# Part of the nearest-neighbour scoring moved beside the second pass of the first product

## The edit

The 16 tiles of the last two groups are scored by quarters: quarter 3 for all 16 tiles, then quarter 2, 1 and 0. The first three of these rounds (48 scans) stand between the blocks of the second pass, in three stretches of its 81 slots; the fourth follows it. The rows of the second pass come in the order 0, 11, 10, ..., 1, its ring has three slots instead of four, and z work is set by a table of slots. The second product takes its groups in the order 6, 7, 0, ..., 5; its matmuls begin at scan 60 and still make up 36 steps by the end of the scores. The stationary operands are read from `zTh` and `zTl` without copies. The keys of the early scans lie in a part of `y1` and of `aggT`; the first group of the second product is copied to `aggT`, which was cleared and added to before.

```diff
+EARLY = 2
 HEAD_STEPS = 36
-FIRST_TILE = 10
+FIRST_SCAN = 60
...
-    R2 = 4
+    R2 = 3
...
+    order = list(range(NG - EARLY, NG)) + list(range(NG - EARLY))
+    early_tiles = range((NG - EARLY) * GT, NT)
+    scans = [(t, q) for q in reversed(range(NQ)) for t in early_tiles]
+    EARLY_SCANS = len(scans)
+    LATE_QUARTER = EARLY_SCANS - len(early_tiles)
+    scans += [(t, q) for t in range((NG - EARLY) * GT) for q in range(NQ)]
+    SCANS = len(scans)
+    group_ends = [LATE_QUARTER + (p + 1) * GT if p < EARLY else EARLY_SCANS + (p + 1 - EARLY) * GT * NQ
+                  for p in range(NG)]
+    final_q = [0 if e < EARLY_SCANS else NQ - 1 for e in range(SCANS)]
+
+    def units_by(w):
+        return max(0, (w + 1 - 2 * FIRST_SCAN) * HEAD * TPB // (2 * (SCANS - FIRST_SCAN)))
+
+    def chains_by(e):
+        return units_by(2 * e + 1) // (TPB * BPG)
...
+    rows2 = [0] + list(range(LONE - 1, 0, -1))
+    pass2 = [(i, ib, jb) for i, ib in enumerate(rows2) for jb in range(ib + KEEP + 1, NB)]
+    z_rows = list(range(LONE, NB)) + rows2
+    FULL = NB - LONE
+    row_end = {}
+    for m, (i, ib, jb) in enumerate(pass2):
+        row_end[i] = m
+
+    z_slot = []
+    for v in range(NB):
+        z_slot.append(max(z_slot[-1] + 3 if v else 0, row_end[v - FULL] + 1 if v >= FULL else 0))
+    SLOTS2 = z_slot[-1] + 3
+    quarter_rows = [max(z_rows.index(ib) for ib in range(q * TPB, (q + 1) * TPB)) + 1 for q in range(NQ)]
+    scan_slots = [(13, 28), (30, z_slot[quarter_rows[1] - 1] + 2), (53, SLOTS2 - 1)]
+    assert scan_slots[0][0] > z_slot[quarter_rows[3] - 1] + 1 and scan_slots[0][1] >= z_slot[quarter_rows[2] - 1] + 2
+
+    def scans_by(m):
+        n = 0
+        for first, last in scan_slots:
+            if m >= first:
+                n += len(early_tiles) * (min(m, last) - first + 1) // (last - first + 1)
+        return n
...
-        ps_rs, ps_z, ps_zt = (gb[:, k, :] for k in range(3))
+        ps_rs, ps_z, ps_zt = gb[:, 0, :], px[:, 0, :], px[:, 1, :]
...
+        early_keys = (y1[:, 0:QW], aggT[:, LONE * BLK:])
...
-        rows2 = [i // 2 + (i % 2) * (LONE // 2) for i in range(LONE)]
...
+        def keys_of(e):
+
+            return early_keys[e % 2] if e < EARLY_SCANS else keys[:, e % NQ, :]
+
+        def keys_held_by(e):
+
+            if e < EARLY_SCANS or e == EARLY_SCANS:
+                return e - 2
+            return e - NQ if e - NQ >= EARLY_SCANS else -1
...
@@ scalar
-            def stationary(t, par):
-                for dst, src in ((stat_h, zTh), (stat_l, zTl)):
-                    ins = act.activation(dst[:, par, :], src[:, ds(t * P, P)].bitcast(F32), ACT.Copy)
-                ins.then_inc(stat_ready, 1)
...
+            def seed(w):
+
+                e, h = divmod(w, 2)
+                q = scans[e][1]
+                if w < 2:
+                    act.wait_ge(bits_set, 1)
+                else:
+                    act.wait_ge(half_ready, w - 1)
+                act.wait_ge(sqb_done, quarter_rows[q])
+                cols = slice((2 * q + h) * HW, (2 * q + h + 1) * HW)
+                act.activation(gb[:, 2 * h:2 * h + 2, :].rearrange("p a b -> p (a b)"), sqb[:, cols], ACT.Copy
+                               ).then_inc(seeded, 1)
+
+            def take_scores(e):
+                for h in range(2):
+                    act.wait_ge(gram_ready, 2 * e + h + 1)
+                    if h == 0 and keys_held_by(e) >= 0:
+                        act.wait_ge(quarter_free, keys_held_by(e) + 1)
+                    act.activation(keys_of(e)[:, h * HW:(h + 1) * HW],
+                                   gb[:, 2 * h:2 * h + 2, :].rearrange("p a b -> p (a b)"),
                                    ACT.Copy).then_inc(half_ready, 1)
+                    if e + 1 < SCANS:
+                        seed(2 * (e + 1) + h)
...
+            for m in range(SLOTS2):
+                for v in range(NB):
+                    if m == z_slot[v] + 1:
+                        z_high(v)
+                    if m == z_slot[v] + 2:
+                        z_seed_row(v)
+                if m == scan_slots[0][0] - 1:
+                    seed(0)
+                    seed(1)
+                for e in range(scans_by(m - 1), scans_by(m)):
+                    take_scores(e)
+            for e in range(scans_by(SLOTS2), SCANS):
+                take_scores(e)
+                for p in range(NG - 1):
+                    if e == group_ends[p] + (2 if p == 0 else 3):
+                        exp_group(p)
...
@@ tensor
+            def score_half(e, h):
+
+                t, q = scans[e]
+                if h == 0 and (e == 0 or scans[e - 1][1] != q) and e <= LATE_QUARTER:
+                    pe.wait_ge(zl_done, quarter_rows[q])
+                pe.wait_ge(seeded, 2 * e + h + 1)
+                high, low = zTh[:, t * P:(t + 1) * P], zTl[:, t * P:(t + 1) * P]
+                for c in range(2):
+                    bank = gb[:, 2 * h + c, :]
+                    at = (4 * q + 2 * h + c) * BLK
+                    cols = slice(at, at + BLK)
+                    pe.matmul(bank, high, zTh[:, cols], start=False, stop=False, skip_group_check=True)
+                    pe.matmul(bank, high, zTl[:, cols], start=False, stop=False, skip_group_check=True)
+                    mm = pe.matmul(bank, low, zTh[:, cols], start=False, stop=True, skip_group_check=True)
+                mm.then_inc(gram_ready, 1)
...
+            for m in range(SLOTS2):
+                if m < len(pass2):
+                    i, ib, jb = pass2[m]
+                    first = jb == ib + KEEP + 1
+                    if first and i >= 1:
+                        pe.wait_ge(usum_ready, FULL + i - 1)
+                    pe.wait_ge(loaded[m % R2], 16 * (uses1(m % R2) + m // R2 + 1))
+                    for jt in range(TPB):
+                        mm = pe.matmul(pp[:, 0, i % 2, :], y1[:, (jb * TPB + jt) * D:(jb * TPB + jt + 1) * D],
+                                       ring2[:, m % R2, jt * BLK:(jt + 1) * BLK],
+                                       start=(first and jt == 0), stop=(jb == NB - 1 and jt == TPB - 1))
+                    mm.then_inc(p2_rows if jb == NB - 1 else p2_blocks, 1)
+                for v in range(NB):
+                    if m == z_slot[v]:
                         z_product(v)
-                    elif n == 1:
+                    if m == z_slot[v] + 1:
                         z_transpose(v)
-                    else:
+                    if m == z_slot[v] + 2:
                         z_squares(v)
-                else:
-                    v = FULL + i - 1
-                    most = NB - 1 - (ib + KEEP + 1)
-                    if k == 0:
-                        z_product(v)
-                    if k == min(1, most):
-                        z_transpose(v)
-                    if k == min(2, most):
-                        z_squares(v)
-            z_product(NB - 1)
-            z_transpose(NB - 1)
-            z_squares(NB - 1)
-
-
-            pe.wait_ge(zl_done, NB)
+                if m == scan_slots[0][0] - 2:
+                    pe.wait_ge(zl_done, 1)
+                    some = slice(LONE * BLK, (LONE + 1) * BLK)
+                    for k in range(4):
+                        mm = pe.matmul(gb[:, k, :], zTh[:, LONE * BLK:LONE * BLK + P], zTh[:, some],
+                                       start=True, stop=True)
+                    mm.then_inc(bits_set, 1)
+                for e in range(scans_by(m - 1), scans_by(m)):
+                    score_half(e, 0)
+                    score_half(e, 1)
...
+            for e in range(scans_by(SLOTS2), SCANS):
+                if e in table_at:
+                    in_table = table_at[e]
+                    odd_steps = units_by(2 * e - 1) // (2 * STEP_BLOCKS * TPB)
+                    pe.wait_ge(prod_free, 2 * IBS * (odd_steps + 1))
+                    x_w2(in_table, px)
+                for h in range(2):
+                    w = 2 * e + h
+                    score_half(e, h)
+                    for unit in range(units_by(w - 1), units_by(w)):
...
@@ vector
+            def sum_of_row(v):
+                ib = z_rows[v]
+                if v < FULL:
+                    if v:
+                        dve.wait_ge(z_ready, v)
+                    dve.tensor_copy(usum[:], banks1[ib % BANKS1]).then_inc(usum_ready, 1)
+                else:
+                    i = v - FULL
+                    dve.wait_ge(p2_rows, i + 1)
+                    cols = slice(ib * BLK, (ib + 1) * BLK)
+                    dve.tensor_tensor(aggT[:, cols], pp[:, 0, i % 2, :], aggT[:, cols], ALU.add).then_inc(usum_ready, 1)
...
+            def scan(e):
+
+                t, q = scans[e]
+                p, k = order.index(t // GT), t % GT
+                slot = (p % EARLY) * GT + k
+                best = cand[:, slot, q * TOP:(q + 1) * TOP]
+                final = q == final_q[e]
+
+                dve.wait_ge(half_ready, 2 * e + 2)
+                apart(dve)
```

(204 more changed lines are left out.)

195 lines of the change are left out of this document (61 added, 134 removed).

## What the kernel has to compute

```python
def _lap_mul(A, x):
    d = 1.0 / jnp.sqrt(jnp.sum(A, axis=-1))
    return d[:, None] * (A @ (d[:, None] * x))
z = _lap_mul(A, x) @ W1 + b1
z = jax.nn.leaky_relu(z, negative_slope=0.1)
sq = jnp.sum(z * z, axis=-1)
d2 = sq[:, None] + sq[None, :] - 2.0 * (z @ z.T)
d2 = jnp.maximum(d2, 0.0)
S = jnp.sqrt(d2 + 1e-10)
S = jnp.exp(-S / (2.0 * sigma))            # sigma = 1
order = jnp.argsort(-S, axis=-1)
ranks = jnp.argsort(order, axis=-1)
S = jnp.where(ranks < k, S, 0.0)           # k = 4
A2 = S + A
out = _lap_mul(A2, x) @ W2 + b2
...
x = _layernorm(x + out, axis=-1)
```

## Where the time went without the edit

| what | us |
|---|---|
| median of three runs (2900.4 to 2905.13) | 2900.62 |
| the profiled execution, its own time | 2904.36 |
| its span in the trace | 2902.2 |
| busy: TensorE / VectorE / ScalarE | 2630.5 / 2096.1 / 1168.9 |
| last run of blocks of the first pass, start and length | 817.69, 9.70 |
| last long run of blocks of the second pass, start and length | 1116.34, 17.33 |
| scans are seen at VectorE from 1,165 to 1,340 us | 37 |
| load of the last weights' input, at the end of the scores | 2458.8 |
| one seed / one copy of ScalarE (128x1024) | 1.03 / 1.02 |

### One profiled run, no edit

How to read it: one execution, slowest core, us unless ns; L and a number is a source line. 1 busy time by engine, 2 the same in 40 slices (tenths; PEclk the granted TensorE clock), 3 DMA queues, 4 the chain that set the end, 5 groups by cost and what they waited for, 6 DMA issues and landing times.

```text
span 2902.2 us, 22472 instructions
## 1 busy us (share of the span) xinstructions
PE 2630.5 (91%) x7780; PEld 1444.5 (50%) x7780; DVE 2096.1 (72%) x2312; ACT 1168.9 (40%) x1387; POOL 337.2 (12%) x348
## 2 busy tenths in 40 slices
PE   0468989999999998868999999999999999999997
PEld 0133434444444444545666666666666666444443
DVE  5888876666521112999999999999999999233276
ACT  0000000000000001988788888878888887000000
POOL 0000000000000000000000000000000000667760
PEclk9778999999999999999999999999999999999998
DMA  9999987877647774002344434444344443999995
GB/s 371 398 393 411 370 353 297 343 299 284 249 169 272 281 275 170 19 0 79 125 140 144 152 133 150 145 143 148 131 158 147 139 150 133 344 358 367 363 338 191
DMA packets 123164, 662.31 MB, mean 228 GB/s; under 512 B 14256, under 2 KB 39344, under 8 KB 47536
## 3 DMA queue, kind: packets, MB, share of 16 engines
q1 hardware_dynamic: 95776, 627.28, 56.9%
q0 software_dynamic: 9344, 20.99, 2.3%
q10 hardware_dynamic: 17936, 12.65, 1.5%
HBM read 652.48 MB, written 8.39 MB: 228 GB/s over the span
## 4 chain that ended last, share of the span: by engine, by line
PE 52%; issue 32%; DVE 8%; POOL 5%; ACT 2%; DMA 1%; POOLq 0%; DVEq 0%; ACTq 0%
PE pp L775 21%; PE pp L709 9%; PE gb L751 6%; PE gb L753 6%; PE gb L752 6%; POOL rows L496 5%; DVE cand L980 3%; DVE cand_at L985 3%; ACT y L562 1%; ACT gb L553 1%; PE pp L698 1%; PE gb L681 1%; PE pp L788 0%; PE pp L669 0%; DMA a_tail<-adjb 0%
## 5 line engine op out<-in xcount | busy, mean ns | idle before, releaser
L751 PE MATMUL gb<-zTh,stat_h 128*128 128x512 f32 x1024 | 579.3, 566 | 53.9 <-ACT gb L553 53.9
L980 DVE MAX8 cand<-y 128x8 f32<-128x2048 f32 x256 | 583.8, 2281 | 28.0 <-ACT y L562 26.6
L562 ACT ACTIVATE y<-gb 128x1024 f32<-128x1024 f32 x512 | 522.7, 1021 | 200.4 <-PE gb L753 188.3
L985 DVE FIND_INDEX8 cand_at<-cand,y 128x8 uint32<-128x2048 f32 x256 | 584.9, 2285 | 0.3 <-issue 0.3
L851 DVE TENSOR_TENSOR acc<-acc,ring 128x2048 f32<-128x2048 f32 x202 | 463.1, 2292 | 151.7 <-DMA ring<-adjb 149.7
L775 PE MATMUL pp<-a_ring,ycur 128*128 128x512 f32 x1152 | 564.7, 591 | 0.0
L553 ACT ACTIVATE gb<-sqb 128x1024 f32<-128x1024 f32 x512 | 526.6, 1029 | 16.8 <-PE gb L742 0.6
L753 PE MATMUL gb<-zTh,stat_l 128*128 128x512 f32 x1024 | 405.2, 396 | 0.0
L752 PE MATMUL gb<-zTl,stat_h 128*128 128x512 f32 x1024 | 403.6, 394 | 0.0
L775 PE MATMUL pp<-a_tail,ycur 128*128 128x512 f32 x896 | 388.7, 595 | 0.6 <-DMA a_tail<-adjb 0.6
L669 PE MATMUL pp<-ring,y 128*128 128x512 f32 x720 | 329.1, 613 | 40.3 <-ACT d_all L516 22.5
(11 more groups left out here) (105 smaller groups left out, 1072.8 us busy)
## 6 DMA issues: line engine op xcount, KB each, us to landing
ring<-adjb SPq DMA_DIRECT2D x308, 1024.0 KB, 9.6
a_ring<-adjb SPq DMA_DIRECT2D x144, 1024.0 KB, 4.8
a_tail<-adjb SPq DMA_DIRECT2D x112, 1024.0 KB, 7.3
aggT<-adjb SPq DMA_DIRECT2D x26, 1024.0 KB, 12.5
ycur<-x SPq DMA_DIRECT2D x8, 512.0 KB, 6.2
yw_table<-xw_g POOLq DMA_DIRECT2D x8, 512.0 KB, 4.5
rows<-yw_table,nb_all POOLq DMA_INDIRECT x256
xb<-x ACTq DMA_DIRECT2D x8, 512.0 KB, 13.1
```

The source lines that it names most:

```text
L562: act.activation(keys[:, q, (h % 2) * HW:(h % 2 + 1) * HW], gb[:, 2 * (h % 2):2 * (h % 2) + 2, :].rearrange("p a b -> p (a b)"), ACT.Copy) ...
L751: pe.matmul(bank, stat_h[:, par, :], zTh[:, cols], start=False, stop=False, skip_group_check=True)
L980: dve.max(cand[:, k % 2, q * TOP:(q + 1) * TOP], keys[:, q, :]).then_inc(knn_step, 1)
L985: dve.max_index(cand_at[:, k, q * TOP:(q + 1) * TOP], cand[:, k % 2, q * TOP:(q + 1) * TOP], keys[:, q, :]).then_inc(quarter_free, 1)
```

## Expected

TensorE bounds the second pass; VectorE sets the pace when scoring starts, then both are nearly full. On TensorE, 448 + 60 + 1,061 = 1,569 us against 1,632, last stage unchanged: 2,837 us, between 2,810 and 2,862.

## Measured

Change in run time: -1.6%.

The changed kernel takes 2,853.89 us (median of four runs, 2,849.81 to 2,857.61) against 2,900.51 us before: a ratio of 0.9835, 95% interval 0.9818 to 0.9853, or 46.6 us less. The profiled execution has a span of 2,853.4 us.

What follows compares the result with a forecast made beforehand.

Steps and rivals of the forecast that it cites:

- The main cause: Stretch after the second pass: TensorE's work is only moved, its waiting for VectorE goes; 63 us less, chance 0.94 for faster.
- the mixed stretch: Scores alternating with second-product matmuls: 196 scans with all 1,152 records, 529 + 495 + 27 + 10 = 1,061 us.
- The strongest case against: Second pass: scans and blocks in turn, 11.7 us a slot, about 715 us, whole about 3,100 us; slower had chance 0.04.
- The last stage: After the last scores: stays at 443 us, as the same 36 steps of the second product are done ahead.
- The matmuls for the tables of the later gather: In the stretch of 196 scans with products: 27 us of the 1,061 us.
- edges: In the stretch of 196 scans with products: an allowance of 10 us, as before.
- The 12 scans without such matmuls: Between second pass and products: 12 scans at VectorE's pace of about 5 us, 60 us.
- that pace should hold: Second pass with 48 scans: a slot needs 6.1 us of TensorE and 4.6 of VectorE, so 448 us in all.
- The 130 us for the 48 scans' matmuls: Second pass: 48 scans at 2.7 us of TensorE each add 130 us of scores to the 318 us.

## Afterwards

### Why the prediction was right, and why the gain came out smaller

**The main cause.** The forecast was that TensorE's work is only moved, and that what goes is time in which TensorE waits for VectorE, which finds the eight largest scores of a tile against 2,048 nodes (a scan). That held. The kernel became 46.6 us faster (2,900.51 to 2,853.89 us) because 48 scans run beside the second pass, where VectorE had been busy 71.4 of 321.2 us. With those 48 scans put behind the second pass and everything else of the change kept, the kernel took 2,935.5 us, 81.7 us more: a scan costs 4.7 us behind the second pass, at VectorE's pace, and 2.9 us beside it, nearly its matmuls alone.

**The place, the order and the rest.** The edits without the move are not a gain: that kernel is 33 us slower than the kernel before, which took 2,902.1 us beside it. Its second pass is 13 us shorter (308.1 against 321.2 us: with the new order of rows and slots only 6.3 us instead of 21.8 pass between its last block and the first scores), and the mixed stretch, in which scores and matmuls of the second product alternate, 61 us shorter, as it holds 196 scans instead of 216; but 60 scans run without products instead of 40, which costs 108 us. The move has to pay for this first. The prediction did not separate these parts; it compared sums of TensorE's time, which hold them all but the 13 us.

**The strongest case against** the change was that blocks, scores, copy and scan would run in turn, 11.7 us a slot and about 715 us for the second pass. It took 449.2 us, with TensorE busy for 439.1 of them. The slots overlap.

**Term by term.** The last stage (443 us forecast, 443.2 measured) and the mixed stretch (1,061 and 1,060.1 us) came out, the second in part by luck. The matmuls for the tables of the later gather, for which no row was given, kept TensorE busy for 13.6 us of it where 27 were counted, and TensorE was idle for 6.0 us where 10 were counted for edges, so that scores and products took about 1,040 us where 1,024 (529 + 495) were counted. That TensorE sets the pace in the mixed stretch was shown by starting the matmuls of the second product at scan 90 instead of 60: VectorE's work stayed the same and the kernel took 41 us more. The 12 scans without such matmuls took 64.5 instead of 60 us; VectorE also had the last of the 48 scans to do then, which it began at 1,286.8 us.

**The step that missed** is "that pace should hold" for the second pass: as a slot (one block and one scan) needs 6.1 us of TensorE and 4.6 of VectorE, the pass with its 48 scans was put at TensorE's work alone, 448 us, with no allowance for stalls. It was counted from 827 us, while the first block came at 834.1 us, so that 441 us of it belong to the second pass; the pass took 449.2. The missing 8 us are mainly one wait: at the end of the pass TensorE stood still for 7.55 us, because VectorE, idle itself, held a scan whose scores were not there yet ahead of the z work of the last row (the short steps that turn a row of the first product into z). With the scans taken one slot later in VectorE's queue, and nothing else moved, TensorE waited 1.9 us, the pass took 440.2 us, 9.1 us less, and the kernel 2,842.6 us, 11.3 us less than the change. In the changed kernel VectorE stood idle for 3.86 us ahead of that scan, until 1,268.6 us, although the z work behind it had its input at 1,267.7 us. The Trainium skill, PSUM — Partial Sum Buffer, section Engine vs sequencer instructions, says that the queues of ScalarE, VectorE and GpSimd are strictly first in, first out; the trace agrees, as the z work did not pass the scan. The clock adds about 1.7 us: it was granted at 0.50 (1.2 GHz) from 1,276 to 1,279 us, behind the wait, and the same 39 records took 10.3 us of busy time instead of 8.6.

Two errors in the same term nearly cancel, which is luck: the second pass of the kernel before was taken to end at 1,145 us, 10 us before the first scores (1,155.3 us), and the new order of rows, which the sum did not credit, makes the pass 13 us shorter. The 130 us for the 48 scans' matmuls were sound: without the long wait the scans made the pass 132 us longer (440.2 against 308.1 us).

Of the 16.4 us between the forecast gain of 63 and the measured 46.6, the second pass has 8.3, the scans without products 4.5, and the first pass 2.3, which ended later in the profiled execution. The four kernels of the experiments have the same first pass, and there the second pass began between 834.5 and 835.0 us instead of 836.4, so that most of the 2.3 differs from one execution to the next. The mixed stretch gives 0.9 back, and 2.2 lie between the difference of the medians and that of the two profiled spans (48.8).

### What to carry to other kernels

To gain from moving work of a second engine under a stage that the first engine bounds, count what the first engine pays for it in the new place (here 2.9 us a scan) against the pace at which it ran in the old one (4.7 us), and subtract what the new order forces, here 20 more scans without products. The moved work also takes a place in its engine's queue: look at each short step that the bound engine waits for, and put it ahead of long work whose data come later. Doing this for the z work was worth 9 us of a second pass of 449, without any change of the work.

### What the runs showed that was not expected

- A scan seems to cost TensorE a little more among the products than among the blocks. From 196 to 166 scans the mixed stretch shrank by 88.3 us, and TensorE's busy time in it by 86.7 (2.9 each); with the better queue order the 48 scans made the second pass 440.2 - 308.1 = 132 us longer, 2.75 each. From 216 to 196 scans, between the kernels before and after, the stretch shrank by 60.9 us (3.0 each), but 5.7 us of that was one wait of TensorE for VectorE in the kernel before, and the busy time fell by 55.2 (2.8 each). Whether the small difference is real is open.
- This wait cost more than its length: behind 7.55 us without work TensorE was granted 0.50 of its clock (1.2 GHz) in the window from 1,276 to 1,279 us, and 1.00 (2.4 GHz) both ahead of the wait and from 1,279.5 us on. With the wait cut to 1.9 us the clock stayed at 1.00, and the same work behind it took 1.7 us less of busy time.
- The last stage took 443.4 us in the kernel before, 443.2 in the kernel after, and 439.1 to 441.6 us in the four kernels of the experiments, whose edits do not touch it. What makes these 4 us was not tried; differences of that size between two of these kernels are not explained by their edits.
